# Twelve extra matmuls in three waits of TensorE at the end of the attention part of a decoder layer

**Profiler page.** The page is one execution under the profiler, slowest core; times in us unless marked ns, Lnnn a source line. Parts: engine busy times, 40 slices in busy tenths (PEclk is TensorE's granted clock), DMA queues, the critical chain, the costliest instruction groups (busy, mean ns, idle before and its releaser), DMA issues.

```text
span 421.1 us, 7263 instructions; the slowest of 8 cores (415.5 to 421.1 us)
## 1 busy us (share of the span) xinstructions
PE 377.8 (90%) x2692; PEld 326.0 (77%) x2692; DVE 264.3 (63%) x513; ACT 221.0 (52%) x410; POOL 126.4 (30%) x160
## 2 busy tenths in 40 slices
PE   3567998986979898978999999999999999999995
PEld 1555777764757676746899898998998989989894
DVE  4745755568565746176756767568666686676734
ACT  3423536652434334552782855937659377394750
POOL 8933513464132000000034061160520614306430
PEclk9999999969775756695899999999999999999998
DMA  7866555413521100021313211223032230320001
GB/s 168 201 169 127 135 119 154 103 63 78 129 57 49 20 2 11 2 101 33 111 69 114 100 42 72 101 102 112 2 112 101 100 98 18 113 101 2 2 0 39
DMA packets 17979, 34.02 MB, mean 81 GB/s; under 512 B 8144, under 2 KB 12472, under 8 KB 15768
## 3 DMA queue, kind: packets, MB, share of 16 engines
q1 hardware_dynamic: 17432, 32.74, 27.6%
q0 software_dynamic: 512, 0.82, 0.8%
HBM read 23.63 MB, written 0.41 MB: 57 GB/s over the span
## 4 chain that ended last, share of the span: by engine, by line
PE 52%; DVE 1%; issue 0%
PE ex_p_e L1626 22%; PE ex_p_h L1611 21%; PE ex_p_c L1642 3%; PE ex_p_l L1574 2%; PE ex_p_x L1592 2%; PE ex_p_l L1592 2%; PE ex_p_l L1582 1%; PE ex_p_c L1562 0%; DVE ex_y L1737 0%; PE ex_p_c L1636 0%; DVE x_all L1744 0%; DVE ex_eo L1733 0%; DVE ex_inv L1742 0%
## 5 line engine op out<-in xcount | busy, mean ns | idle before, releaser
L1611 PE MATMUL ex_p_h<-ex_slots_hi,w_store 128*128 128x512 f32 x256 | 79.9, 394 | 0.0
L1626 PE MATMUL ex_p_e<-ex_w_hi,ex_h_hi 128*128 128x256 f32 x256 | 72.5, 283 | 0.0
L1626 PE MATMUL ex_p_e<-ex_w_hi,ex_h_lo 128*128 128x256 f32 x256 | 71.9, 281 | 0.0
L1626 PE MATMUL ex_p_e<-ex_w_lo,ex_h_hi 128*128 128x256 f32 x256 | 71.9, 281 | 0.0
L1709 DVE TENSOR_TENSOR ex_h_lo<-ex_h,ex_h_hi 128x512 fp32r<-128x512 f32 x64 | 43.3, 697 | 21.8 <-ACT ex_h_hi L1818 21.8
L1611 PEld LDWEIGHTS ex_p_h<-ex_slots_hi,w_store 128*128 128x128 f32 x256 | 47.8, 189 | 9.3
L1817 ACT ACTIVATE ex_h<-ex_p_h,b 128x512 f32<-128x512 f32 x64 | 44.2, 690 | 19.9 <-PE ex_p_h L1611 14.7
L1611 PE MATMUL ex_p_h<-ex_slots_lo,w_store 128*128 128x512 f32 x128 | 49.9, 390 | 0.0
L1626 PEld LDWEIGHTS ex_p_e<-ex_w_hi,ex_h_hi 128*128 128x128 f32 x256 | 48.3, 189 | 0.4
L1626 PEld LDWEIGHTS ex_p_e<-ex_w_hi,ex_h_lo 128*128 128x128 f32 x256 | 48.3, 189 | 0.3
L1626 PEld LDWEIGHTS ex_p_e<-ex_w_lo,ex_h_hi 128*128 128x128 f32 x256 | 48.4, 189 | 0.0
(11 more groups left out here) (281 smaller groups left out, 837.4 us busy)
## 6 DMA issues: line engine op xcount, KB each, us to landing
w_raw<-in_ffn_w_dram SPq DMA_DIRECT2D x16, 1024.0 KB, 5.0
qm_hi<-c_q_hi SPq DMA_DIRECT2D x32, 50.0 KB, 2.1
shared<-in_ctx_t_dram SPq DMA_DIRECT2D x4, 362.0 KB, 5.5
k_store<-c_k_hi SPq DMA_DIRECT2D x16, 90.5 KB, 2.1
b<-in_ffn_b_dram SPq DMA_DIRECT2D x8, 128.0 KB, 2.9
w_raw<-in_ffn_slots_dram SPq DMA_DIRECT2D x1, 1024.0 KB, 5.1
qm_hi<-s_q_hi SPq DMA_DIRECT2D x16, 50.0 KB, 3.0
qm_lo<-s_q_lo SPq DMA_DIRECT2D x16, 50.0 KB, 2.7
```

The costliest lines, as they stand in the source:

```text
L1611: mm = pe.matmul(p_h[m % 3][:, 0:R], w[:, c, cols], a[:, c, :], start=n == 0, stop=n == 3 * DC - 1)
L1626: mm = pe.matmul(p_e[b % 2][:, 0:D], a[:, m, rows], w[:, m, :], start=m == 0 and n == 0, stop=m == HC - 1 and n == 2)
```

**Starting point.**

| what | value |
| --- | --- |
| time, median of 3 runs | 419.76 us (418.51 to 421.11) |
| profiled execution, its own time | 423.06 us |
| span of its slowest core (core 3) | 421.1 us |
| spans of the 8 cores | 415.5 to 421.1 us |
| mean granted TensorE clock of core 3; of the others | 0.911; 0.915 to 0.924 |
| TensorE (PE) busy, whole span | 377.8 us, 90% |
| VectorE (DVE), ScalarE (ACT), GpSimd (POOL) busy | 63%, 52%, 30% |
| PE's idle waits from 184 to 204 us on core 3 | 1.9 us for `xn_tokens`, 1.0 us for `route_store`, 1.4 us at the change of blocks |
| granted clock, 184 to 188 / 188 to 192 / 192 to 196 / 196 to 200 / 200 to 204 us, core 3 | 1.00 / 0.69 / 0.50 / 0.50 / 0.60 |
| the same on core 1 | 0.84 / 0.50 / 0.50 / 0.88 / 1.00 |
| the same on core 5 | 0.77 / 0.50 / 0.50 / 0.53 / 1.00 |

**Reference program.**

```python
def layer(x, ctx):
    x = x + self_attention(layernorm(x))            # RoPE, causal, 16 heads of 16
    x = x + cross_attention(layernorm(x), ctx, ctx) # 361 keys
    return x + soft_moe(layernorm(x))

def soft_moe(x):                                    # E, S = 8, 128; HID = 1024
    xn = rmsnorm(x, norm_gamma)
    sn = rmsnorm(slot_embeds, slot_norm_gamma)
    logits = jnp.einsum('bnd,esd->bnes', xn, sn)
    dispatch = jax.nn.softmax(logits, axis=1)
    combine = jax.nn.softmax(logits.reshape(b, n, e * s), axis=-1)
    slots = jnp.einsum('bnd,bnes->besd', xn, dispatch)
    h = jax.nn.gelu(jnp.einsum('besd,edh->besh', slots, w1) + b1, approximate=False)
    eo = (jnp.einsum('besh,ehd->besd', h, w2) + b2).reshape(b, e * s, DIM)
    return jnp.einsum('bmd,bnm->bnd', eo, combine)
```

**Modification.** Twelve matmuls of 128 rows of weights by 512 columns in fp32r are added to PE's order for the last batch element: five ahead of the wait for `xn_ready`, three ahead of the wait for `xnT_left`, four behind the last transposition of the block. They read `snT_hi`, which is complete by then, and write `p_o`, whose content nobody reads any more. They wait for nothing and signal nothing. Nothing else is changed.

```diff
+            def spare_products(n):
+                for _ in range(n):
+                    pe.matmul(p_o[:], snT_hi[:, 0, 0:P], snT_hi[:, 0, 0:512], start=True, stop=True)
+
             def transpose_xn(b):
+                if b == B - 1:
+                    spare_products(5)
                 pe.wait_ge(xn_ready, b + 1)
...
             def first_logits(b):
-
+                if b == B - 1:
+                    spare_products(3)
                 pe.wait_ge(xnT_left, b + 1)
                 pe.wait_ge(xnT_rounded, b + 1)
...
                 pe.transpose(p_q[0:S, AT_T:AT_T + P], dispatch[:, b, :], ident[:]).then_inc(firstT_made, 1)
+                if b == B - 1:
+                    spare_products(4)
```

**Outcome.** Faster: a run takes 0.62% less time than it did.

| | before | with the twelve matmuls |
| --- | --- | --- |
| time, median | 419.76 us | 417.10 us |
| ratio, 95% interval | | 0.9938 [0.9921, 0.9954] |
| profiled execution, its own time | 423.06 us | 417.98 us |
| span of its slowest core (core 3 in both) | 421.1 us | 416.2 us |
| mean granted clock of the 8 cores | 0.911 to 0.924 | 0.934 to 0.949 |

What follows compares the result with a forecast made beforehand. PE at the low clock was taken to bound the stretch into the experts; 1.0 + 3.7 = 4.7 us saved on core 3, about 3.2 on most others, taken as 3.8 off 419.76: 416.0 us, range 413.8 to 419.2.

Steps and rivals of the forecast that it cites:

- the clock: PE on the last batch element: granted clock, falling from 1.00 to 0.50 at about 189.5 us before, was expected to stay 1.00.
- The extra matmuls fit into their waits: Five matmuls (1.3 us) in a 1.9 us wait, three (0.75) in 1.0, four (1.0) in 1.4, delaying next to nothing.
- never rest over about 0.7 us: With the twelve matmuls in the three waits, PE would have no rest longer than about 0.7 us.
- The blocks change about 1.0 us sooner: Last logits end over 1 us earlier, DVE's last maximum (1.22 us) starts earlier, so blocks change about 1.0 us sooner.
- The opening of the experts falls to about 3.8 us: PE's 7.5 us of small matmuls on core 3 take about 3.8 at full clock, about matched by DVE and ACT.
- The slowest core decides; 3.8 us off: Whole kernel: core 3 saves 4.7 us, most others about 3.2; the slowest decides, so 3.8 us off 419.76.
- the two terms: On core 3, 1.0 us from the earlier change of blocks plus 3.7 us from the experts' opening, together 4.7 us.
- within 1%: Outcome case for the whole time, chance 0.52, against 0.43 for faster by over 1% and 0.05 for slower.
- The way to the other side, a fall that only moves: Clock falls later, low stretch covers layer 1's start, extra matmuls (0.5 us each) overrun waits by 1 us or more: 421.5 us.

**Why the prediction was right about the clock and too large in the gain.**

**The cause of the gain.** The twelve matmuls hold TensorE's granted clock at 1.00 (2.4 GHz) where it had fallen to 0.50 (1.2 GHz). Before, every core worked at 0.50 up to and into the opening of the experts, for 10.2 us on six cores and for 13.7 us on two; with the change all 8 cores of the profiled execution show 1.00 there. With the same twelve matmuls cut to 16 columns the clock fell again on all 8 cores and the time was 0.9988 [0.9960, 1.0016] of that before; with 512 columns it is 0.9938 [0.9921, 0.9954], 417.10 after 419.76 us. So it is the work on the columns that counts, and not the instructions' presence, places or number. The Trainium skill, in "TensorE: Matmul & The Clock Gate", Part 1, says of this clock that "the default state is throttled, and activity releases the throttle". The traces agree, with 1.00 on 8 of 8 cores with 512 columns and a fall on 8 of 8 with 16.

**The extra matmuls fit into their waits.** Forecast: five, three and four of them in waits of 1.9, 1.0 and 1.4 us, delaying next to nothing. Right: 0.72, 0.29 and 0.30 us of the waits were left. Without the last four the experts began 0.14 us earlier, which is all that was seen of a delay. That TensorE would then never rest over about 0.7 us missed one wait of 0.83 us, in the opening.

**The blocks change about 1.0 us sooner.** Right: the stretch from the last transposition of `xn` to the first `fill_slots` went from 6.30 to 5.22 us on every core, 1.08 us less. The last token logits end sooner, and VectorE's last maximum, of 1.22 us, no longer waits 0.55 us for them: it starts 3.53 us after the transposition of `xn`, no longer 4.75.

**The opening of the experts falls to about 3.8 us. This is the step that failed.** The forecast halved PE's 7.5 us of small matmuls and took it that DVE and ACT, splitting the slots, would just about keep pace; that made 3.7 us saved on core 3 and about 2.2 on the others. The opening takes 4.93 us on every core, so the saving was 2.56 us on the two cores that had needed 7.49 and 1.59 us on the six that had needed 6.52. At the full clock TensorE is through with its work before the slots are split. `fill_slots` makes them in two halves; ScalarE rounds each (0.69 us) and VectorE makes each remainder (0.74 us). The second expert's logits, which write into the bank of the second half, waited 0.83 us for the end of the second remainder, about 196.7 us on core 3. Two chains lead there nearly at once: ScalarE's second rounding ended at 195.79, and VectorE, which had first made the low part of the first layer's weights (2.29 us from 193.10), began the two remainders back to back only at 195.31, the second at 195.97. Of the wait, VectorE's other work is thus worth 0.2 us at most, an estimate from these rows; the rest is the chain through `fill_slots` and ScalarE. Before, the wait was 0.0 on the two cores with the longest low stretch, hidden under slow matmuls, but the other six already waited 0.42 to 0.49 us for the same remainder. With these logits in a free bank, besides the twelve matmuls, the opening took 3.85 us, the forecast's figure, and the time was 0.9907 [0.9872, 0.9941] of that before. What was forecast as TensorE's saving had in part become a wait on a buffer.

**The slowest core decides; 3.8 us off.** Also too large, since it leaned towards core 3, the slowest of the profiled execution, which had lost a microsecond more than most in the opening. With the two terms as measured, six of the eight cores save 1.08 + 1.59 = 2.67 us, and the time fell by 2.66; that the two agree to a hundredth is luck, as the interval of the times runs from 1.9 to 3.3 us. The forecast was 416.0 us in a range of 413.8 to 419.2; 417.1 lies inside it, in the case "within 1%", which had been given 0.52.

**The way to the other side, a fall that only moves.** It did not happen with all twelve in the profiled execution, but the danger was real. With only the five matmuls of the longest wait the clock fell on all 8 cores, only later; on six of them the low stretch then covered the whole opening and part of the first layer, and the time was 1.0003 [0.9980, 1.0025] of that before. With the five and the three, and none at the change of blocks, two of eight cores still fell at the change of blocks and took 6.8 instead of 4.9 us for the opening.

**Why 13.7 us at half clock are worth only 3.9.** On core 3 the clock was at 0.50 for about 0.5 us before 190, for the 12 us to 202 and for 1.2 us behind that (from windows of 0.88, 0.50 and 0.70), 13.7 us in all. The window between, columns as in the other windows:

```profile
190.00:202.00 12.00, 10.40 (x40) 9.16 (x41) 7.04 (x11) 3.62 (x8) 1.81 (x2) 0.50 0.28 94
```

The two stretches gave back 1.08 + 2.56 = 3.64 us, and the rest of the span, which began with 0.6 us at the low clock, another 0.26. The Trainium skill, "TensorE: Matmul & The Clock Gate", section Terms, prices throttled time at that time times the share of pulses held back, which here would be an estimated 6.8 us. The measurement is a little over half of that, and decides. TensorE was idle for about 2.1 of those 13.7 us (1.6 between 190 and 202, 0.5 before), waiting for VectorE's split and at the change of blocks, and a faster TensorE shortens such waits little; and 1.08 us turned into the wait for the split slots, as the free bank showed. By an estimate from these figures 11.6 us of work at half speed less that wait leave 4.7 us; where the remaining 0.8 went is not shown.

**What to carry to other kernels.**

Where the granted clock falls behind a chain of short waits, matmuls of full width that write to a dead bank can hold it, but filling the longest wait alone only moved the low stretch onto the work behind it. Here the second wait had to be filled as well; without the matmuls of the third, six of eight cores kept the clock and the ratio was 0.9941 instead of 0.9938. Price the gain landmark by landmark: for each engine that the faster PE will now have to wait for, look for the dependency that slow matmuls used to hide, a reused bank above all, since freeing it shortened the opening by another 1.08 us here. Read the trace of more than one core for that: the slowest core showed no wait for the bank before the change, and six others showed 0.42 to 0.49 us of it. Compare stretches between the same two landmarks on every core, not spans: the slowest core's span fell by 4.9 us in two single executions, of which 2.7 was the change as most cores had it.

**What the runs showed of the hardware that was not expected.**

- Waits far shorter than the stretch at low clock are enough for a fall. With the first wait filled down to 0.72 us and the second left at 1.01 us, the clock had fallen on 8 of 8 cores before the wait at the change of blocks began, 0.8 to 2.4 us after the wait of 1.01 us had ended. In the full change PE rested 0.72, 0.29, 0.43, 0.30 and 0.83 us within 10 us, and the clock stayed at 1.00.
- The same order of work with the same idle times can keep the clock on one core and lose it on another of the same execution: with the 1.09 us wait at the change of blocks six cores kept it and two did not. What tells them apart stays open; the traces show no difference in PE's work between them.
- The length of a low stretch varies: before the change 13.7 us on cores 3 and 5 and 10.2 us on the other six, 13.6 us on a core with only five matmuls (from windows of 0.67 and 0.92), 6.9 us on a core that fell at the change of blocks and had PE busy throughout from then on (192.3 to 199.2 us, from windows of 0.58 and 0.71).
